# A graph layer on one core: later projections, a shorter root, drawn-ahead table loads, and the two transfers of a refill issued behind two units

## The edit

The projection of a block moves two units back on TensorE, and the stages behind it by up to two; in the last pair the logarithm, the tanh and what they need move one unit forward. The inverse square root is made in eight dependent operations in place of ten, with other constants. ScalarE runs a small Ln or Tanh on an unused tile ahead of the first logarithm, the first tanh and the second logarithm. The last block's rows are scaled by VectorE. ScalarE issues one transfer of its two of a refill behind each of two successive units; before, it issued both behind the first.

```diff
--- before.py
+++ after.py
@@ -61,19 +61,19 @@
 
 
 AHEAD = 2 * PERIOD
-FIRST_EVEN, EVEN_PE, EVEN_ACT = 30, 17, 16
+FIRST_EVEN, EVEN_PE, EVEN_ACT = 30, 19, 16
 STORED = 2
-PAIR_PE = dict(project=1)
-PAIR_ACT = dict(lift=0, v_tanh=4, squares=9, log=14, tanh=19,
+PAIR_PE = dict(project=3)
+PAIR_ACT = dict(lift=0, v_tanh=6, squares=9, log=14, tanh=19,
                 store_0=AHEAD + 5, store_1=AHEAD + 6, store_2=AHEAD + 7, store_3=AHEAD + 8)
-PAIR_DVE = dict(sums=6, y=11, log_argument=16, m_norm=21, coefs=26, residual=AHEAD + 1, variance=AHEAD + 2,
+PAIR_DVE = dict(sums=7, y=11, log_argument=16, m_norm=21, coefs=26, residual=AHEAD + 1, variance=AHEAD + 2,
                 shift=AHEAD + 3)
 PAIR_POOL = dict(rest=26)
-SHORT_ACT = dict(lift=0, v_tanh=4, squares=7, log=10, tanh=13, store_0=21, store_1=22, store_2=23, store_3=24)
-SHORT_DVE = dict(sums=6, y=9, log_argument=12, m_norm=15, coefs=18, residual=21, variance=22, shift=23)
+SHORT_ACT = dict(lift=0, v_tanh=5, squares=7, log=10, tanh=13, store_0=21, store_1=22, store_2=23, store_3=24)
+SHORT_DVE = dict(sums=7, y=9, log_argument=12, m_norm=15, coefs=18, residual=21, variance=22, shift=23)
 SHORT_POOL = dict(rest=19)
-LAST_ACT = dict(v_tanh=20, squares=23, log=26, tanh=28)
-LAST_DVE = dict(sums=22, y=25, log_argument=28, m_norm=30, coefs=31, residual=31, variance=31, shift=31)
+LAST_ACT = dict(v_tanh=20, squares=23, log=25, tanh=27)
+LAST_DVE = dict(sums=22, y=25, log_argument=28, m_norm=29, coefs=30, residual=31, variance=31, shift=31)
 
 LOAD_X, STORE, LAST_X, SHORT_STORE = 8, 14, 26, 30
 
@@ -88,6 +88,7 @@
          self.rest, self.part) = self.views(near, n, (2, 2, 2) + 9 * (1,))
         (self.rsq, self.arg, self.rec, self.lg, self.alpha, self.beta_2, self.double, self.dot, self.c_y, self.c_b,
          self.y_sq) = self.views(far, n, (2,) + 10 * (1,))
+        self.arg_rec = far[:, 2 * n:4 * n]
         self.n = n
 
     @staticmethod
@@ -163,6 +164,7 @@
         b_layer = sb("b_layer", [P, D])
         ident = sb("ident", [P, P])
         ones = sb("ones", [P, 1])
+        unused = sb("unused", [P, 8])
         b_sq = sb("b_sq", [P, 2])
         x_sq = sb("x_sq", [P, ALL_TILES])
         x_dot = sb("x_dot", [P, ALL_TILES])
@@ -379,17 +381,17 @@
 
 
                 half, t, clamped = N.half[:, 0:n], N.norm[:, 0:n], N.clamped[:, 0:n]
-                guess = N.rsq[:, 0:n]
-                v.tensor_scalar(half, clamped, -0.5, None, ALU.mult)
+                guess, z = N.rsq[:, 0:n], N.arg_rec[:, 0:n]
                 step(v.tensor_scalar(guess.bitcast(I32), clamped.bitcast(I32), -0.5, ROOT_GUESS, ALU.mult, ALU.add))
-                for i in range(3):
-                    step(v.tensor_tensor(t, half, guess, ALU.mult))
-                    step(v.tensor_tensor(t, t, guess, ALU.mult))
-                    made = guess if i < 2 or rsq is None else rsq
-                    last = v.scalar_tensor_tensor(out=made, in0=t, scalar=1.5, in1=guess, op0=ALU.add, op1=ALU.mult)
-                    if i < 2:
-                        step(last)
-                return last
+                v.tensor_scalar(half, clamped, -27.0 / 1024.0, None, ALU.mult)
+                step(v.tensor_tensor(t, clamped, guess, ALU.mult))
+                step(v.tensor_tensor(z, t, guess, ALU.mult))
+                step(v.scalar_tensor_tensor(out=t, in0=z, scalar=-10.0 / 3.0, in1=z, op0=ALU.add, op1=ALU.mult))
+                step(v.scalar_tensor_tensor(out=guess, in0=t, scalar=5.0, in1=guess, op0=ALU.add, op1=ALU.mult))
+                step(v.tensor_tensor(t, half, guess, ALU.mult))
+                step(v.tensor_tensor(t, t, guess, ALU.mult))
+                return v.scalar_tensor_tensor(out=guess if rsq is None else rsq, in0=t, scalar=0.5625, in1=guess,
+                                              op0=ALU.add, op1=ALU.mult)
 
             def norm(N, step, n):
                 step(root(N, step, n))
@@ -572,6 +574,12 @@
                     step(root(N, step, n, N.scale))
                     v.scalar_tensor_tensor(out=N.shift, in0=N.mean_sum, scalar=-0.5, in1=N.scale,
                                            op0=ALU.mult, op1=ALU.mult).then_inc(s["shift_made"], 1)
+                    if c == PAIRS:
+                        dve.wait_ge(s["shift_made"], c + 1)
+                        for i, t in enumerate(tiles):
+                            last = v.tensor_scalar(y[:, t, :], y[:, t, :], N.scale[:, i:i + 1], N.shift[:, i:i + 1],
+                                                   ALU.mult, ALU.add)
+                        last.then_inc(out_made, 1)
 
                 return (("sums", sums), ("y", y_of_v), ("log_argument", norms_and_log),
                         ("m_norm", lambda: ask_tanh(N, step, s, c)),
@@ -619,10 +627,12 @@
 
             def refills(u):
 
+
                 g = u // 2 - 1 + IN_SLOTS
-                if u % 2 == 0 and IN_SLOTS <= g < PAIRS * PAIR_STEPS:
-                    act.wait_ge(unit_multiplied, u)
-                    load_adj(act, *divmod(g, PAIR_STEPS), QUADS_OF_ACT)
+                if IN_SLOTS <= g < PAIRS * PAIR_STEPS:
+                    if u % 2 == 0:
+                        act.wait_ge(unit_multiplied, u)
+                    load_adj(act, *divmod(g, PAIR_STEPS), QUADS_OF_ACT[u % 2:u % 2 + 1])
 
             def high(u):
                 h = SPLITS.index(u)
@@ -684,6 +694,13 @@
                 act.wait_ge(s["tanh_asked"], count + 1)
                 a.activation(N.th, N.m_norm, ACT.Tanh).then_inc(s["tanh_taken"], 1)
 
+            prepared = itertools.count()
+
+            def prepare(function):
+
+                n = next(prepared)
+                a.activation(unused[:, n:n + 1], ones[:, :], function)
+
             def number_stages(p):
                 N, s = L_numbers[p], L_s
                 return (lambda: take_log(N, s, "log_asked", "log_taken", p), lambda: take_tanh(N, s, p),
@@ -737,7 +754,7 @@
                 return lift + (("v_tanh", v_tanh), ("squares", squares),
                                ("log", lambda: take_log(N, s, "log_asked", "log_taken", c)),
                                ("tanh", lambda: take_tanh(N, s, c))) + \
-                    tuple((f"store_{i}", lambda i=i: scale(i)) for i in range(n // STORED))
+                    tuple((f"store_{i}", lambda i=i: scale(i)) for i in range(n // STORED) if c < PAIRS)
 
             def tail():
                 lift_block(BLOCKS - 1)
@@ -749,13 +766,15 @@
             act.dma_start(w_embed[:, 0:D], embed).then_inc(embed_in, DMA)
             act.dma_start(b_embed[:, :], embed_bias.rearrange("(a n) -> a n", a=1).to_broadcast([P, D]))\
                 .then_inc(embed_in, DMA)
+            act.wait_ge(consts_set, 2)
             take_first_log, take_first_tanh, take_h_log = number_stages(0)
             for g in range(PERIOD + 1):
                 if g < PERIOD:
                     lift_x(g)
                 if g > 0:
                     take_u(g - 1)
-                run(((12, take_first_log), (13, take_first_tanh)), g)
+                run(((11, lambda: prepare(ACT.Ln)), (12, take_first_log), (12, lambda: prepare(ACT.Tanh)),
+                     (13, take_first_tanh), (13, lambda: prepare(ACT.Ln))), g)
             load_adj(act, 0, FILLED_BY_SP, QUADS_OF_ACT)
             for g in range(4):
                 take_px(g)
```

## The program it belongs to

```python
def log_map_zero(y): n = _norm(y); return jnp.arctanh(jnp.clip(n, 0.0, MAX_TANH)) * y / n
def exp_map_zero(v): n = _norm(v); return jnp.tanh(n) * v / n
def h_mul(x, W):     return exp_map_zero(log_map_zero(x) @ W)

h = h_mul(x, embed)
h = h_add(h, embed_bias[None, :])
neigh = exp_map_zero(adj @ log_map_zero(h))
out = h_mul(jnp.concatenate((x, neigh), axis=1), layer)
out = h_add(out, layer_bias[None, :])
return layernorm(x + out)
```

## The kernel as it stood

| | us |
|---|---|
| median of 3 runs | 937.28 |
| lowest, highest | 937.17, 943.62 |
| profiled execution, its own time | 945.2 |
| its span in the profile | 943.0 |
| PE (TensorE) busy in the span | 887.1 (94%) |
| DVE (VectorE) busy | 781.2 (83%) |
| POOL (GpSimd) busy | 730.6 (77%) |
| ACT (ScalarE) busy | 396.7 (42%) |

### One profiled run, no edit

The page is one execution under the profiler, slowest core; times in us unless marked ns, Lnnn a source line. Parts: engine busy times, 40 slices in busy tenths (PEclk is TensorE's granted clock), DMA queues, the critical chain, the costliest instruction groups (busy, mean ns, idle before and its releaser), DMA issues.

```text
span 943.0 us, 10206 instructions
## 1 busy us (share of the span) xinstructions
PE 887.1 (94%) x3096; PEld 548.1 (58%) x3096; DVE 781.2 (83%) x1408; ACT 396.7 (42%) x694; POOL 730.6 (77%) x646
## 2 busy tenths in 40 slices
PE   7789999999999999999999999988999999998970
PEld 7645456666666656666666566645665655665640
DVE  4997976698889889888898889866888887988976
ACT  7841534344335443444335433334334443354432
POOL 7560699887988889888987888777887878889740
PEclk9999999999999999999999999998999999998995
DMA  9999999999999999999999999999999999999500
GB/s 204 231 316 305 315 304 307 322 331 337 326 323 325 353 332 330 318 350 338 325 336 318 346 328 324 299 307 294 314 322 321 342 324 313 330 325 322 161 23 22
DMA packets 283909, 282.02 MB, mean 299 GB/s; under 512 B 9936, under 2 KB 281936, under 8 KB 283856
## 3 DMA queue, kind: packets, MB, share of 16 engines
q1 hardware_dynamic: 147056, 140.99, 52.9%
q10 hardware_dynamic: 133920, 132.53, 47.7%
q0 software_dynamic: 2880, 7.87, 2.8%
HBM read 277.15 MB, written 4.19 MB: 298 GB/s over the span
## 4 chain that ended last, share of the span: by engine, by line
PE 78%; DVE 8%; ACT 5%; ACTq 4%; issue 3%; POOL 1%; DMA 0%; SPq 0%; DVEq 0%
PE psum L909 44%; PE psum L922 10%; PE psum L921 10%; PE psum L923 10%; ACTq L278 4%; DVE a_in L370 2%; PE psum L969 2%; ACT L L697 1%; POOL a_low L829 1%; PE psum L970 1%; ACT L L665 1%; ACT a_high L634 1%; ACT u_squared L669 1%; ACT y L657 1%; PE psum L957 0%
## 5 line engine op out<-in xcount | busy, mean ns | idle before, releaser
L829 POOL TENSOR_TENSOR a_low<-a_in,a_high 128x512 fp32r<-128x512 f32 x472 | 588.9, 1281 | 121.3 <-ACT a_high L634 121.0
L370 DVE STREAM_TRANSPOSE a_in<-a_in 128x2048 f32<-128x2048 f32 x256 | 575.0, 2288 | 90.2 <-DMA a_in<-adj 88.9
L909 PE MATMUL psum<-a_in,L 128*128 128x512 f32 x1104 | 520.1, 599 | 0.0
L634 ACT ACTIVATE a_high<-a_in 128x1024 fp32r<-128x1024 f32 x236 | 246.8, 1056 | 462.0 <-issue 194.8
L909 PEld LDWEIGHTS psum<-a_in,L 128*128 128x128 f32 x1104 | 209.3, 191 | 169.2 <-issue 149.6
L921 PE MATMUL psum<-a_high,L_high 128*128 128x512 f32 x472 | 280.2, 594 | 2.9 <-POOL a_low L829 2.8
L922 PE MATMUL psum<-a_low,L_high 128*128 128x512 f32 x472 | 187.9, 398 | 0.0
L923 PE MATMUL psum<-a_high,L_low 128*128 128x512 f32 x472 | 185.9, 394 | 0.0
L921 PEld LDWEIGHTS psum<-a_high,L_high 128*128 128x128 f32 x472 | 89.7, 190 | 74.0 <-issue 62.8
L922 PEld LDWEIGHTS psum<-a_low,L_high 128*128 128x128 f32 x472 | 89.4, 189 | 66.6 <-issue 55.6
L923 PEld LDWEIGHTS psum<-a_high,L_low 128*128 128x128 f32 x472 | 88.6, 188 | 21.0
(11 more groups left out here) (196 smaller groups left out, 523.8 us busy)
## 6 DMA issues: line engine op xcount, KB each, us to landing
a_in<-adj SPq DMA_DIRECT2D x260, 512.0 KB, 10.7
a_in<-adj ACTq DMA_DIRECT2D x252, 512.0 KB, 12.9
x_rows<-x POOLq DMA_DIRECT2D x32, 128.0 KB, 6.6
x_all<-x SPq DMA_DIRECT2D x28, 128.0 KB, 4.3
out<-y POOLq DMA_DIRECT2D x28, 128.0 KB, 5.7
x_all<-x SPq DMA_DIRECT2D x6, 64.0 KB, 2.4
out<-y SPq DMA_DIRECT2D x6, 64.0 KB, 1.8
x_all<-x ACTq DMA_DIRECT2D x2, 64.0 KB, 2.3
```

Of the source, the lines that this page charges most:

```text
L370: v.transpose(unit, unit).then_inc(unit_turned, 1)
L634: a.activation(a_high[:, h % HIGH_SLOTS, :, :].rearrange("p i (g r) -> p g i r", r=R), a_in[slot][:, :, columns_of(at)].rearrange("p g (i ...
L829: last = g_e.tensor_tensor(a_low[slot][:, :, columns], a_in[slot][:, :, columns], rounded.bitcast(F32), ALU.subtract)
L909: last = t_e.matmul(bank, L[:, UNIT_TILES * w + i, :], a_in[slot][:, :, at + R * i:at + R * (i + 1)], start=begins and i == (SPLIT_TILES i ...
```

## Forecast, written ahead of the run

The prediction took the kernel as bound by TensorE from 120 us on. It summed 937.3 - 7 (wait and clock) - 3 (head) - 3 (tail) = 924 us, with 913 to 936 us in 8 of 10 cases.

## On the chip

The edit cost 1.2% of the run time.

| | before | after |
|---|---|---|
| median (runs) | 937.22 us (4) | 956.93 us (4) |
| lowest, highest | 936.59, 943.62 | 945.32, 962.09 |
| profiled execution, its own time | 945.2 | 962.09 |
| its span | 943.0 | 960.0 |
| DVE busy | 781.2 | 799.4 |

The ratio of the times is 1.0123, with a 95% interval of 1.0062 to 1.0184: slower, where faster was forecast. The profile after is of the longest of its four executions (962.09 us).

A forecast was written before the change was run, and what follows sets the result against it.

The forecast's parts named there:

- The wait that the change was to end: Main stage: TensorE's 8.9 us of waits at L969 for the lifted block mostly end; 7 us gained, clock included.
- The clock: Main stage: clocks of 0.98 and 0.97, worth about 5.4 us, mostly recover as pauses end; counted within the 7 us.
- The 2.90 us that I gave to the pair of issues: ScalarE: its pair of issues takes 2.90 us; parting it brings the lifted block's copy sooner behind the unit.
- The head: 3 us from table loads and the root: Ahead of the main stage: two 1.28 us table loads drawn ahead, two square roots two operations shorter; 3 us together.
- The tail: 3 us: Behind the main stage: three roots 1.2 us, last block's scaling on VectorE about 1, earlier logarithm and tanh about 1.
- The root: two dependent operations fewer: Head and tail: each square root loses two dependent operations of about 0.2 us; three roots behind the main stage save 1.2.
- The other side: Main stage: late half refills delay VectorE; TensorE pauses 2 us in eight pairs, 16 us back, 940 us; over 1% slower 0.05.

## Looking back

### Why the prediction was wrong

**The main cause.** The kernel became slower because the stages of a pair were moved: the projection of a block from behind units 1 and 17 to 3 and 19, and the norms and their tanh by one and two units. With these places alone put back, the changed kernel took 931.03 us in place of 956.93; with these places alone changed, the old kernel took 955.05 us (940.02 to 969.88 in four executions) in place of 937.96. Every kernel with the late projection had a median of 952 us or more (seven of them), and every one with the early projection 942.12 us or less. In the profile of the changed kernel the loss is 88 matmuls fewer between 700 and 880 us (501 against 589), while adj came at 290 GB/s in place of 324.

**The wait that the change was to end.** I counted 7 us of gain from TensorE's 8.9 us of waits for the lifted block and the clock's falls behind them. The wait did end, and between 500 and 700 us the changed kernel started 673 matmuls against 634. This is the step that failed: it took the main stage for bound by TensorE alone, and so counted the later places as a gain without a cost. Alone they cost 17 us (955.05 against 937.96), and within the whole change 26 us (956.93 against 931.03). Where TensorE is never idle it takes adj at 333 to 338 GB/s, and the slices of the two profiles have 284 to 353 in the main stage: the two are nearly in balance, with six slots as the reserve. In place of the wait that had ended, TensorE waited 24.4 us for GpSimd's rests of units that had landed late. With the old places and the parted transfers those waits were 6.2 us, and the wait for the lifted block was down to 1.5 us as well.

**The clock.** It was counted within the 7 us. In the changed kernel the granted clock is 1.00 between 500 and 700 us (0.98 before), but 0.97 between 700 and 880 us: it was at half (1.2 GHz) for 3.4 us from 723.3, 784.7 and 842.8 us on, each time at the end of 2.4 to 3.6 us in which TensorE was idle (worked out from the trace). With the old places and the parted transfers it did not fall before 901.8 us.

**The parted transfers.** ScalarE's two transfers of a refill, issued behind two units, were to bring its copy of the block sooner, and they helped: alone they made the kernel before 0.9910 of its time (930.96 us), and the wait for the lifted block fell from 8.9 to 4.7 us. About 4 us of it came in the head, which the forecast did not name: the steady run of 108 matmuls began at 79.57 us in place of 83.62, as one issue fewer of 2.90 us stood in the chain ahead of it. The 2.90 us that I gave to the pair of issues was that of one issue in the head; between 300 and 600 us ScalarE's issues took 0.6 us at the median.

**The head: 3 us from table loads and the root.** With the parted transfers alone the steady run began at 79.57 us, with all of the change at 79.54. With all of the change but the parted transfers it began at 84.10 us, against 83.62 before. So the table loads and the root gave nothing there: the three loads of 1.28 us all stand in the chain, where one did before.

**The tail: 3 us.** From the copy of the last block to the end, 912.31 to 943.0 us before and 932.02 to 960.0 after, 2.7 us were indeed saved. But ahead of that copy the last pair lost time. From the last packet of adj to the start of the last transposition it took 15.1 us before and 19.6 after (worked out from the trace), and the chain has a single small operation of the new root with 4.29 us.

**The root: two dependent operations fewer.** The count was right and the price wrong. The operation at L389 reads the same SBUF tile twice. Its line of the kernel after (shortest, median, longest ns), and VectorE and GpSimd around its longest:

```profile
L389 DVE SCALAR_TENSOR_TENSOR psum<-pair_far x21: 174/800/5508, 178.9 to 891.7; 128x8 f32<-128x8 f32 x14, 128x16 f32<-128x16 f32 x7
...
308.36 5.51 DVE L389 SCALAR_TENSOR_TENSOR psum<-pair_far 128x16 f32<-128x16 f32 x1
...
307.65 7.40 POOL L848 TENSOR_TENSOR a_low<-a_in,a_high 128x512 fp32r<-128x512 f32 x6
```

The old root's step, with one input in PSUM, took 166 ns at the median and 176 at most. The 21 operations in its place took 174 to 5508 ns and 27.6 us in all, where at 0.17 us each they would have taken 3.6; two operations of 0.2 us fewer in each of the 21 roots save about 8 us. So VectorE lost time by the new root. With the stages back the whole change took 931.03 us (ratio 0.9937), and the parted transfers alone 930.96 (0.9910), so root, table loads and tail together gave nothing that these runs show.

**The other side.** I named it as VectorE turning late, with TensorE pausing for it, 940 us and a chance of 0.05. TensorE's pauses came, for GpSimd's rests and not for VectorE, and the reason given, half of each refill issued a unit later, was refuted: that part is the one that helped. The chance was far too small for a kernel whose transfers are busy throughout.

**What is open.** It is not shown how the late places bring down the rate of the transfers. The slow stretch itself, with issues of about 3 us and more, is not theirs alone: the kernel before had it from 600 to 650 us, and with the parted transfers alone issues still took 3.0 to 3.1 us at the median between 680 and 880 us, in an execution of 932.89 us. In the profile of the changed kernel it began near 600 us and did not end. The profiles of other executions with the late places were faster (940.02 and 942.57 us) and show it only later, so the places alone do not fix when it starts. Ruled out are ScalarE's issues ahead of its rounding (956.85 us with the order turned), the parted pair (956.04 us without it), and the early issue of the refills (954.15 us with each a unit later). The time by which VectorE has a unit transposed before TensorE needs it, its lead, is left undecided. Shortened alone to 9.4 us, from 10.2 to 12.5, it cost nothing clear (942.12 us, ratio 1.0008 with an interval of 0.9963 to 1.0053); given back in part with the projection late, one execution of ten took 929.94 us and eight took 944.85 to 955.81; and the kernel with least of it (2.4 us), which had the norms two units later still, was the slowest, 972.04 us. The places of the projection and of the stages behind it were not tried apart beyond this. TensorE's pauses of before, as a time in which the transfers catch up, do not explain it either: with the early places and the parted pair those for the lifted block were 1.5 us, and the kernel took 931.03 us.

### What to carry to other kernels

When an engine is busy all the time and the transfers are too, read both rates before a wait is priced: the busy engine's demand (here 335 GB/s) against what the transfers bring over the whole kernel (here down to 290). Where the two are this close, a new order of stages cannot be priced from the busy engine's waits alone: with the early places (1.5 us of waits for the lifted block left) the kernel took 931 us, and with the late ones (none left) 957. Move the stages of a software pipeline and its issues in separate kernels, since here one part took 0.9% off the time and another added 1.0%, and time many executions, as kernels with a median above 950 us had single ones of 930 and 940 us.

### What the runs showed of the hardware

A VectorE operation with both inputs in SBUF waited for GpSimd. At 308.36 us an operation on 128x16 elements took 5.51 us, within a string of six GpSimd subtractions that read SBUF (307.65 to 315.05 us); the shortest from that line took 174 ns. The Trainium skill, SBUF — State Buffer, section "Who interferes with whom", says that a VectorE instruction with two SBUF inputs contends with a GpSimd instruction that reads SBUF; the trace agrees, with 5508 ns against 174.

The transfers of one kernel went at two rates with the DMA share unchanged: 334 GB/s at a share of 1.10 (300 to 500 us) and 290 GB/s at 1.11 (700 to 880 us), with ScalarE's issues at 0.4 us and then 3.4 us at the median. The Trainium skill, DMA: Bandwidth & Descriptors, section "Issuing engines are not separate DMA queues", says that issuing from several engines only saves the time that issuing takes, "which is usually small relative to the DMA itself". The trace agrees up to 600 us, with 0.4 us beside 12.2 us from issue to landing, and differs from 680 us on, with 3.4 us beside 16.0.
